# The sums of the down weights for the seven products: on DVE in the last pass instead of on GpSimd in the second pass

## The diff under test

The background steps now convert all gate and up pieces, then all down pieces. Each down piece goes through the same ring of four buffers as the others and is stored as one of four quarter arrays. GpSimd's sums, their buffers, semaphores and stores are gone. The last pass loads four arrays into the places of b11, b12, b21 and b22 (b12 lies where the sum DT2 will be), and in tiles 8 to 23, behind block 5 of the tile, DVE makes the four sums of one of 16 slices in place.

```diff
-    scr_d7 = [dscr("scr_d7_%d" % x, [128, 16, 512], FP8) for x in range(7)]
+    scr_d4 = [dscr("scr_d4_%d" % x, [128, 16, 512], FP8) for x in range(4)]
...
-    GU0 = 85
...
-    gu = [("tern", w, b) for w in range(2) for b in range(64)]
-    tern = gu[:GU0]
-    for m in range(16):
-        tern += gu[GU0 + (128 - GU0) * m // 16:GU0 + (128 - GU0) * (m + 1) // 16]
-        tern += [("tern", 2, 2 * m + o) for o in (0, 1, 32, 33)]
+    tern = [("tern", w, b) for w in range(3) for b in range(64)]
...
-            def tt_store(m):
-                for x in range(4):
-                    s.wait_ge(tt_out, 4 * m + (1, 3, 2, 4)[x])
-                    s.dma_start(out=scr_d7[3 + x][:, m, :], in_=tt[x][:]).then_inc(tt_st, 16)
...
+                    if w < 2:
+                        to = scr_w8[w][b % 8, :, b // 8, :]
                     else:
...
+                        to = scr_d4[2 * (b // 32) + b % 2][:, b // 2 % 16, :]
+                    s.dma_start(out=to, in_=pf8[n % 4][:]).then_inc(w8_st[n % 4], 16)
...
-                if 1 <= i <= 7:
-                    s.dma_start(out=D7[i - 1][:], in_=scr_d7[i - 1]).then_inc(d_in, 16)
+                if 1 <= i <= 4:
+                    s.dma_start(out=(DB11, DT2, DB21, DB22)[i - 1][:], in_=scr_d4[i - 1]
+                                ).then_inc(d_in, 16)
...
-                for m, q in dgroups[c - 1]:
-                    b11, b12, b21, b22 = pfd
-                    g.wait_ge(prep_used, q + 1)
-                    if m == 0:
-                        g.wait_ge(row_st, 64)
-                    else:
-                        g.wait_ge(tt_st, 64 * m)
-                    g.tensor_tensor(out=tt[0][:], in0=b12[:], in1=b11[:], op=ALU.subtract,
-                                    saturate=False
-                                    ).then_inc(tt_out, 1)
...
-            t.wait_ge(d_in, 16 * 7)
+            t.wait_ge(d_sum, 4 * 16)
...
+            def d_sums(m):
+                if m == 0:
+                    v.wait_ge(d_in, 16 * 4)
+                v.tensor_tensor(out=DT1[:, m, :], in0=DT2[:, m, :], in1=DB11[:, m, :],
+                                op=ALU.subtract, saturate=False).then_inc(d_sum, 1)
+                v.tensor_tensor(out=DT3[:, m, :], in0=DB22[:, m, :], in1=DT2[:, m, :],
+                                op=ALU.subtract, saturate=False).then_inc(d_sum, 1)
+                v.wait_ge(d_sum, 4 * m + 2)
+                v.tensor_tensor(out=DT2[:, m, :], in0=DB22[:, m, :], in1=DT1[:, m, :],
+                                op=ALU.subtract, saturate=False).then_inc(d_sum, 1)
+                v.wait_ge(d_sum, 4 * m + 3)
+                v.tensor_tensor(out=DT4[:, m, :], in0=DB21[:, m, :], in1=DT2[:, m, :],
+                                op=ALU.subtract, saturate=False).then_inc(d_sum, 1)
...
+                        elif n == 5 and 8 <= i < 24:
+                            d_sums(i - 8)
```

More of the change, by code:

```diff
@@ L126, in build_nc @@
     acc = at("acc", 168, [128, D])
-    pfd = [at("pfd%d" % i, 168 + 0.5 * i, [128, 512], FP8) for i in range(4)]
-    tt = [at("tt%d" % x, 170 + 0.5 * x, [128, 512], FP8) for x in range(4)]
     Gw = at("Gw", 0, [128, 8, KC, 512], FP8)
@@ L250, in build_nc @@
     d_in = sem("d_in")
-    d8_st = [sem("d8_st%d" % i) for i in range(2)]
-    tt_out = sem("tt_out"); tt_st = sem("tt_st")
+    d_sum = sem("d_sum")
     pt_st = [sem("pt_st%d" % b) for b in range(2)]
@@ L363, in build_nc @@
     nterns = {}
-    nfew = {}
     tcount = 0
-    gcount = 0
-    dcount = 0
     for q, st in enumerate(bgflat):
@@ L371, in build_nc @@
             tcount += 1
-            if st[1] < 2:
-                nfew[q] = gcount
-                gcount += 1
-            else:
-                nfew[q] = dcount
-                dcount += 1
     nmods = {}
@@ L400, in bg_src @@
             r // 2, r % 2, :, 512 * cc:512 * (cc + 1)]
[L402 to L406, removed]
     def bg_parts(c):
@@ L579, in _ @@
             x2_store(NX - 1, 1)
-            def tt_store(m):
-                for x in range(4):
-                    s.wait_ge(tt_out, 4 * m + (1, 3, 2, 4)[x])
-                    s.dma_start(out=scr_d7[3 + x][:, m, :], in_=tt[x][:]).then_inc(tt_st, 16)
             def bg_store(q):
                 kind, w, b = bgflat[q]
-                if kind == "tern" and w < 2:
-                    n = nfew[q]
+                if kind == "tern":
+                    n = nterns[q]
                     s.wait_ge(prep_used, q + 1)
[L592 to L599, removed]
-                    else:
-                        s.wait_ge(prep_used, q + 1)
-                        s.dma_start(out=scr_d7[(0, 0, 1, 2)[j]][:, m, :], in_=pfd[j][:]
-                                    ).then_inc(d8_st[m % 2], 16)
+                    if w < 2:
+                        to = scr_w8[w][b % 8, :, b // 8, :]
+                    else:
+                        to = scr_d4[2 * (b // 32) + b % 2][:, b // 2 % 16, :]
+                    s.dma_start(out=to, in_=pf8[n % 4][:]).then_inc(w8_st[n % 4], 16)
             def bg_loads(qs):
@@ L659, in _ @@
                         bg_store(q)
-                    tt_store(15)
                     s.wait_ge(row_st, 64)
                     for i in range(4):
[L663 to L666, removed]
+                        s.wait_ge(w8_st[i], 16 * 48)
                     for t, r in ((sbt, 0), (cb1, 1), (gbt, 2)):
@@ L1573, in bg_step @@
                     v.wait_ge(prep_int, n + 1)
[L1574 to L1587, removed]
+                    if n >= 4:
+                        v.wait_ge(w8_st[n % 4], 16 * (n // 4))
+                    v.tensor_scalar(out=pf8[n % 4][:], in0=si, scalar1=1.0, scalar2=-1.0,
                                     op0=ALU.min, op1=ALU.max, saturate=False
```

## The program it belongs to

```python
# x: [8, 4096, 1024]; attention block first, with a 1024 -> 4096 -> 1024 GELU MLP
x = x + ga * attn_ref(h, ...)                # linear attention, then fc / gelu / proj
h = layernorm(x) * (1 + cb) + sb
x = x + gb * ffn_ref(h, w_gate, w_up, w_down)

def weight_quant(w):                         # ternary weights
    scale = 1.0 / clip(mean(abs(w)), 1e-5)
    return clip(round(w * scale), -1, 1) / scale
def act_quant(x):                            # per token
    scale = 127.0 / clip(max(abs(x), -1), 1e-5)
    return clip(round(x * scale), -128, 127) / scale
def bitlinear(x, w):
    return act_quant(x) @ weight_quant(w).T
def ffn_ref(x, w_gate, w_up, w_down):
    gate = silu(bitlinear(x, w_gate)); up = bitlinear(x, w_up)
    return bitlinear(gate * up, w_down)      # 1024 -> 4096 -> 1024
```

## Baseline

| | before |
|---|---|
| time, 3 runs | median 3119.56 us (2994.21 to 3297.64) |
| the profiled execution | 2987.15 us, span 2985.6 us |
| PE busy | 2845.5 us (95%) |
| DVE busy | 1925.7 us (64%) |
| ACT busy | 1185.4 us (40%) |
| POOL busy | 241.0 us (8%) |

### Its profile

The page is one execution under the profiler, slowest core; times in us unless marked ns, Lnnn a source line. Parts: engine busy times, 40 slices in busy tenths (PEclk is TensorE's granted clock), DMA queues, the critical chain, the costliest instruction groups (busy, mean ns, idle before and its releaser), DMA issues.

```text
span 2985.6 us, 52893 instructions; the slowest of 8 cores (2967.8 to 2985.6 us)
## 1 busy us (share of the span) xinstructions
PE 2845.5 (95%) x17376; PEld 1620.1 (54%) x17490; DVE 1925.7 (64%) x3144; ACT 1185.4 (40%) x2061; POOL 241.0 (8%) x356
## 2 busy tenths in 40 slices
PE   5799999898999999999988999999999999999999
PEld 2566666555676676656665444444444444444444
DVE  3588888864666656666675566666666666556665
ACT  1566666552333233323332255555555555400000
POOL 1111111010000000002232000000000000000000
PEclk8999999999999999999999999999999999999999
DMA  9787777578666566666665422211111111365553
GB/s 228 141 186 182 185 182 179 123 155 243 213 208 198 184 196 197 199 201 187 202 198 161 162 106 78 85 64 43 64 50 57 61 46 57 120 198 176 170 169 113
DMA packets 356373, 445.68 MB, mean 149 GB/s; under 512 B 188036, under 2 KB 227076, under 8 KB 353928
## 3 DMA queue, kind: packets, MB, share of 16 engines
q1 hardware_dynamic: 346120, 417.12, 46.4%
q0 software_dynamic: 9984, 25.17, 5.2%
HBM read 334.18 MB, written 120.60 MB: 152 GB/s over the span
## 4 chain that ended last, share of the span: by engine, by line
PE 66%; DMA 13%; DVE 8%; issue 5%; ACT 3%; SPq 3%; POOL 0%; DVEq 0%; ACTq 0%; POOLq 0%
PE P L1143 15%; PE P L1150 15%; PE P L1164 13%; PE P L994 5%; PE P L964 5%; PE P L1055 5%; DMA prep<-dT 3%; PE P L946 3%; DVE prep L1571 2%; DMA prep<-gT 2%; PE P L1005 2%; PE P L906 1%; DMA x2r<-scr_x 1%; DMA scr_x<-xp 1%; PE P L1042 1%
## 5 line engine op out<-in xcount | busy, mean ns | idle before, releaser
L1143 PE MATMUL P<-Gw,xqT 128*128 128x512 fp8e4 x2048 | 485.5, 380 | 6.3 <-ACT sg L2015 5.9
L1150 PE MATMUL P<-Uw,xqT 128*128 128x512 fp8e4 x2048 | 484.0, 379 | 0.0
L1055 PE MATMUL P<-PJ,hid 128*128 128x512 bf16 x2000 | 445.7, 380 | 4.0 <-ACT hid L1978 1.5
L1978 ACT ACTIVATE hid<-P,fcb_s 128x256 bf16<-128x256 f32 x512 | 214.9, 471 | 483.7 <-PE P L964 483.7
L1164 PE MATMUL P<-D,Ap 128*128 128x512 fp8e4 x1792 | 387.3, 379 | 0.0
L1734 DVE TENSOR_TENSOR pbuf<-sg,P 128x512 f32<-128x512 f32 x256 | 175.6, 686 | 285.4 <-PE P L1150 229.3
L1150 PEld LDWEIGHTS P<-Uw,xqT 128*128 128x128 f16 x2048 | 200.5, 98 | 242.1 <-issue 0.8
L2015 ACT ACTIVATE sg<-P,gs 128x512 f32<-128x512 f32 x256 | 175.7, 687 | 389.2 <-PE P L1143 375.1
L1055 PEld LDWEIGHTS P<-PJ,hid 128*128 128x128 bf16 x2048 | 199.3, 98 | 235.4 <-issue 5.1
L1143 PEld LDWEIGHTS P<-Gw,xqT 128*128 128x128 f16 x2048 | 194.0, 98 | 212.8 <-issue 8.9
L1164 PEld LDWEIGHTS P<-D,Ap 128*128 128x128 f16 x1792 | 175.3, 98 | 211.0
(11 more groups left out here) (141 smaller groups left out, 3495.9 us busy)
## 6 DMA issues: line engine op xcount, KB each, us to landing
prep<-gT SPq DMA_DIRECT2D x128, 256.0 KB, 3.4
prep<-uT SPq DMA_DIRECT2D x128, 256.0 KB, 3.5
prep<-dT SPq DMA_DIRECT2D x128, 256.0 KB, 3.6
x1r<-scr_x SPq DMA_DIRECT2D x64, 512.0 KB, 4.2
scr_p<-pT SPq DMA_DIRECT2D x64, 512.0 KB, 2.8
Ap<-scr_p SPq DMA_DIRECT2D x64, 512.0 KB, 4.7
xr<-x SPq DMA_DIRECT2D x32, 512.0 KB, 5.5
scr_x<-hb SPq DMA_DIRECT2D x32, 512.0 KB, 3.6
```

The lines of the kernel that those rows point to most:

```text
L1055: mm = t.matmul(out=bank[:], lhsT=hid[:, (kc + 16) % 32, 128 * j:128 * (j + 1)], rhs=PJ[:, kc, 512 * n:512 * (n + 1)], start=(kc == first) ...
L1143: mm = t.matmul(out=GB[n % 2][:], lhsT=xqT[i % 2][:, kc, :], rhs=Gw[:, n, kc, :], start=(kc == 0), stop=(kc == KC - 1))
L1150: mm = t.matmul(out=UB[n % 2][:], lhsT=xqT[i % 2][:, kc, :], rhs=Uw[:, n, kc, :], start=(kc == 0), stop=(kc == KC - 1))
L1978: a.activation(out=hid[:, (oc + 16) % 32, :], in_=bank[:, CX * b:CX * b + CX], func=AF.Gelu, bias=fcb[:, oc:oc + 1]).then_inc(gelu_out, 1)
```

## On the chip

New time over old: 0.9859, so faster.

| | before | after |
|---|---|---|
| time | median 3056.89 us of 4 (2988.02 to 3297.64) | median 2951.43 us of 4 (2950.96 to 2951.76) |
| ratio | | 0.9859, 95% interval 0.984 to 0.9878 |
| span of the profiled execution | 2985.6 us | 2950.2 us |
| PE busy | 2845.5 us (95%) | 2863.0 us (97%) |
| DVE busy | 1925.7 us (64%) | 1934.5 us (66%) |

The change makes the kernel 1.4% faster, about 40 us.

The account below looks back on a forecast made before the run. TensorE was taken to bound the kernel. From 2994.2 us (lowest time before), minus 30 plus 2 gave about 2966 us; the stated forecast was 2962 us, range 2935 to 3005.

Parts of the forecast that it names:

- Reading the 159 ns that DVE's int32 step takes longer as GpSimd holding DVE up: Second pass, down pieces: int32 step takes 642 ns beside GpSimd's sums, 483 ns elsewhere; the 159 ns read as GpSimd delaying DVE.
- 23 us of TensorE's idle time: Second pass, before fully connected products and transposes: idle time falls from 28.3 to 5.0 us, about 23 us won.
- 9 us of matmuls at a lower clock: Second pass, 512 FCa matmuls: 130 against 113 ns of busy time each; some 9 us return if the clock stays up.
- The 2 us held back for the waits for weight loads: Second pass: some waits for weight loads remain, so 30 us of gain are counted, not 32.
- the stores of the sums: Four sum stores of each group, for which the DMA issuer waits, go too; no time given.
- The last pass: forecast 2 us slower: Last pass: four added DVE operations in each of 16 tiles cost 0 to 3 us in all, 2 in the sum.
- DVE's sums fit into its idle time: Last pass, behind block 5: 2.8 to 3.1 us of sums; block 6 comes 1 us late, block 7 on time, TensorE unaffected.
- The strongest way to a slower kernel: Last pass: sums of about 1.4 us each cost TensorE 2.5 us a tile, 40 us, ending at 3004; no separate chance.

## Looking back

### Why the prediction was wrong in its size and right in its main mechanism

The forecast was 2962 us. Its sum, 30 us won in the second pass and 2 us lost in the last from a start of 2994.2 us, gives 2966 us; for the 4 us between the two there is no reason, and that they point the right way is luck. The kernel after takes 2951.43 us, 1.4% less than before where the sum had 0.9%. Of the nearly 15 us between sum and result, some 5 lie in the second pass (35 won, not 30), 7 in the last (5 won, not 2 lost) and 3 in the start (before took 2988.02 and 2994.21 us).

**What causes the gain.** The main cause is that GpSimd's subtractions no longer run beside DVE, whose instructions took longer next to them. With those operations cut to 8 of 512 columns and all else as before, the second pass fell from 911.9 to 887.5 us; with 64 such subtractions added to the new kernel, on data that nobody uses, it rose from 876.9 to 899.5 us. That is 23 to 24 us of the 40. Beside 14 of the 16 groups of sums two to four of DVE's conversions were held up, most of them to 1.06 to 1.32 us instead of 0.43 to 0.48. Four times in the stretch DVE then evacuated the projection so late that TensorE stood still, for up to 6.1 us, at the start of the fully connected products.

**Reading the 159 ns that DVE's int32 step takes longer as GpSimd holding DVE up: right.** The mean of the step was 642 ns in the stretch with the sums and 483 ns elsewhere. It is 484 ns throughout in the new kernel, 495 ns with the sums made small, and about 600 ns with them added back. The Trainium skill, page "SBUF — State Buffer", section "SBUF: two separate sides", says that DVE in a two-port mode or with two SBUF inputs and GpSimd take a shared pair of ports by turns, one of them blocked for the other's whole instruction (two inputs count only against a GpSimd instruction that reads SBUF). The trace agrees where it can: an addition with both inputs in SBUF went from 0.69 to 1.33 us beside GpSimd's subtractions, one with an input in PSUM stayed at 0.68, and GpSimd's own took up to 2.14 us instead of 1.09. Whether the conversions, with one input, run in a two-port mode is not shown; they went from 0.48 to 1.31 us.

**Its price, 23 us of TensorE's idle time and 9 us of matmuls at a lower clock, of which 30 were counted: near, and too low.** TensorE's idle time in front of the two kinds of matmul fell from 28.3 us in 280 us to 1.1 us in 260 us. From 1369 us to the end of the conversions the granted clock went from 0.94 to 1.00 of full speed in the mean, and a matmul of the first half of the fully connected layer from 130 to 111 ns of busy time. The 2 us held back for the waits for weight loads were not needed: DVE still waits 42 us for them, and TensorE next to nothing. But the 32 us were more than GpSimd's hold on DVE alone is worth (23 to 24 us), since part of that idle time came from the stores. In the mean of the eight cores TensorE idled 25.8 us in this stretch (from 610 us after the first evacuation of the projection to 30 us before the last), 19.4 without the stores, 10.7 with the sums made small, 0.7 in the new kernel, and 18.6 with the subtractions added to it.

**The step that failed: the stores of the sums were named and not priced.** The prediction said that the four stores of each group go too and gave them no time of their own, neither beside the conversions nor at the start of the last pass. With only these 64 stores left out and all of GpSimd's work in place, the second pass took 903.1 us, 8.8 less than before, and the last part 1311.3 us, 5.3 less. GpSimd's 155.6 us of waits for them are not that cost: with small sums it waited 190.1 us for them, in a kernel 0.7% faster than before. At the start of the last pass what cost was SyncE's order, in which the stores stand ahead of the large weight loads. In the second pass two things end with the stores, delays of the weight pieces in SyncE's order and late sums on GpSimd, and how they share the 8.8 us is open.

**The last pass: forecast 2 us slower, measured 5 us faster.** The stores, and a wait until they had landed, came last before the gate and up weights are loaded. In the kernel before the last four of them were issued from 1630.26 to 1633.93 us, the first large load at 1638.87 us, 27.0 us before the last evacuation of the projection; in the new kernel it is issued 29.9 us before. The last store of the second pass, for which the first SiLU waits, then shared the DMA engines with the end of those loads: 9.84 us against 4.20 us. TensorE's wait for that first SiLU fell from 5.9 to 0.9 us. These are the slowest cores of the two profiles. Over all eight the wait was 1.2 to 5.9 us before, 0.6 and 0.9 us on two cores and none on six after, and none on any core once the 64 stores alone were left out.

The two chains around it, before and then after (start, us, what):

```profile
1667.57 0.70 DVE xp L1614
1668.33 9.84 DMA scr_x<-xp
1678.37 0.70 ACT sg L2015
1679.20 3.57 PE P L1143 x8
```

```profile
1639.63 0.70 DVE xp L1544
...
1640.40 4.20 DMA scr_x<-xp
...
1644.79 0.70 ACT sg L1961
...
1645.62 1.89 PE P L1084 x8
```

After the longer wait the first eight matmuls took 3.57 us, at a granted clock of 0.50 (the lower of the two levels, 1.2 GHz), and after the shorter one 1.89: a further 1.7 us. On these two cores the part after the second pass took 1319.7 and 1312.2 us; the mean of all eight fell by 5.1 us.

**DVE's sums fit into its idle time: right.** Each takes 0.68 to 0.69 us on fp8 data, the four 2.8 us, and TensorE is busy without a gap from 1675 to 2420 us. With the sums cut to 8 columns the part after the second pass took 1312.7 us, with the full ones 1311.5; the difference lies in two cores that waited over 3 us for the first SiLU, before the sums begin. The strongest way to a slower kernel, sums of 1.4 us each that push TensorE, did not come about.

**The rest.** In the second pass 24.4 us (small sums) and 8.8 us (no stores) make 33.2 of 35.0 us, if the two simply add up. The order of the pieces also changed, the down pieces now coming last and no longer mixed with the others; this was not tried by itself. The nearest to it is a pair of kernels that both have GpSimd's operations and no stores of sums: the kernel before without the stores, with 903.1 us in the second pass, and the new one with the subtractions added, with 899.5. The order, together with the buffers that changed with it, is worth no more than these 3.6 us there, which is not clear of the scatter between cores.

### What to carry to other kernels

Before giving work to an idle GpSimd, compare the mean duration of DVE's own instructions in a stretch with and without it: a rise at equal shape is a cost that no wait shows, and it counts when DVE releases what the bounding engine waits for. Where DVE has idle time in front of a later block, doing the same sums there can be free even though it adds busy time, as the four sums of 2.8 us were here. When a change removes transfers from a queue that also issues loads, price them too, most of all at the seam between two stages, where the next stage's large loads stand behind them.

### What the runs showed of the hardware

Not all DVE instructions suffered from GpSimd. These are the instructions on the residual tile in the kernel with the subtractions added back, 1369 to 1620 us (durations in ns, min/median/max):

```profile
L1557 DVE TENSOR_TENSOR x2r<-P,x2r x16: 676/683/691, 1389.0 to 1601.5; 128x512 f32<-128x512 f32 x16
L1561 DVE TENSOR_TENSOR x2r<-x2r,gat x16: 691/746/1148, 1389.7 to 1602.3; 128x512 f32<-128x512 f32 x16
L1564 DVE TENSOR_TENSOR xp<-x2r,xp x16: 691/1010/1331, 1390.7 to 1603.2; 128x512 f32<-128x512 f32 x16
...
L1246 DVE BATCH_NORM_STATS2 st<-x2r x6: 670/677/687, 1426.0 to 1554.9; 128x6 f32<-128x512 f32 x6
```

The addition that reads one operand from PSUM ran beside GpSimd's subtractions in 8 of its 16 cases and stays within 676 to 691 ns, while the same operation with both operands in SBUF reaches 1331 ns. The statistics (one operand in SBUF), at 670 to 687 ns, never ran beside them on this core; on two other cores one pair each did, at 680 and 670 ns. GpSimd pays as well: its subtractions have a mean of 1406 ns here, where the shortest in the kernel before took 1088 ns.
